# Early-fusion block: the first attention's second pass on wanted query columns, its maxima paced from the plan

**Profiler page.** One profiled execution on the slowest core, in us unless ns is written; L12 is line 12 of the kernel. 1 busy time (PEld: TensorE's weight loads), 2 busy tenths in 40 slices (PEclk: granted clock), 3 DMA queues, 4 the chain that ended last, 5 costly groups with the idle time before them and its releaser, 6 DMA issues. The chain is left out here.

```text
span 1819.8 us, 33869 instructions; the slowest of 8 cores (1779.1 to 1819.8 us)
## 1 busy us (share of the span) xinstructions
PE 1618.1 (89%) x10281; PEld 939.8 (52%) x10281; DVE 1297.5 (71%) x2317; ACT 1055.4 (58%) x2033; POOL 428.8 (24%) x344
## 2 busy tenths in 40 slices
PE   3888879996899999999999779937999999999968
PEld 3666656541233433333432545427788777887522
DVE  6999955466898899999880235415888888889834
ACT  3444444330466666666668323405999999999630
POOL 5666631112001000000000233151431343313111
PEclk9999975555699999999999877766999999999858
DMA  6000002787411100000000000010000000000000
GB/s 65 2 2 2 2 18 54 126 141 125 73 33 36 40 1 1 2 1 1 2 1 1 1 1 6 6 36 1 1 1 1 2 1 1 1 1 1 1 1 10
DMA packets 49310, 36.55 MB, mean 20 GB/s; under 512 B 32397, under 2 KB 44400, under 8 KB 49073
## 3 DMA queue, kind: packets, MB, share of 16 engines
q1 hardware_dynamic: 46466, 28.44, 9.1%
q0 software_dynamic: 2352, 5.93, 1.5%
q10 hardware_dynamic: 320, 0.00, 0.0%
HBM read 21.39 MB, written 12.98 MB: 19 GB/s over the span
## 5 line engine op out<-in xcount | busy, mean ns | idle before, releaser
L918 DVE TENSOR_REDUCE t_mx<-t_ps 128x1 f32<-128x454 f32 (+1 forms) x784 | 452.0, 623 | 68.6 <-PE t_ps L735 51.5
L1031 ACT ACTIVATE rows<-t_ps 128x768 f32<-128x768 f32 (+3 forms) x550 | 363.9, 711 | 153.3 <-PE t_ps L751 147.9
L1574 DVE TENSOR_REDUCE nmx_all<-c_ps 128x1 f32<-128x792 f32 (+1 forms) x416 | 382.9, 977 | 68.2 <-PE c_ps L1484 68.2
L1651 ACT ACTIVATE c_ps<-c_ps,nmx_all 128x792 f32<-128x792 f32 (+1 forms) x416 | 371.4, 904 | 37.2 <-DVE nmx_all L1574 32.9
L1484 PE MATMUL c_ps<-c_stackq,c_stackk 128*128 128x396 f32 (+1 forms) x1664 | 371.9, 361 | 7.5 <-DVE c_stackk L1563 5.1
L1484 PEld LDWEIGHTS c_ps<-c_stackq,c_stackk 128*128 128x128 f32 (+1 forms) x1664 | 277.2, 187 | 68.1 <-issue 60.2
L735 PE MATMUL t_ps<-Ks,Qs 96*128 96x454 bf16 (+1 forms) x784 | 283.3, 382 | 19.8 <-issue 9.3
L751 PE MATMUL t_ps<-Qs,Ks 99*128 99x384 bf16 (+3 forms) x1100 | 244.7, 305 | 8.0 <-ACT rows L1031 3.5
L763 PE MATMUL t_ps<-rows,V 128*17 128x384 f32 (+3 forms) x2200 | 207.5, 447 | 1.3 <-ACT rows L1031 1.3
L735 PEld LDWEIGHTS t_ps<-Ks,Qs 96*128 96x128 bf16 x784 | 70.9, 98 | 187.1 <-issue 170.7
L751 PEld LDWEIGHTS t_ps<-Qs,Ks 99*128 99x128 bf16 (+1 forms) x1100 | 95.7, 99 | 128.5 <-issue 78.1
(11 more groups left out here) (241 smaller groups left out, 1920.9 us busy)
## 6 DMA issues: line engine op xcount, KB each, us to landing
Ks<-k_parts SPq DMA_DIRECT2D x18, 396.0 KB, 13.4
h_rows<-rows SPq DMA_DIRECT2D x6, 768.0 KB, 4.9
XH<-in_x SPq DMA_DIRECT2D x3, 729.0 KB, 13.6
k_parts<-XH SPq DMA_DIRECT2D x3, 612.0 KB
k_parts<-XH SPq DMA_DIRECT2D x3, 576.0 KB
v_rows<-V SPq DMA_DIRECT2D x2, 850.0 KB, 20.7
Qs<-q_parts SPq DMA_DIRECT2D x18, 80.0 KB, 2.8
Qs<-q_parts SPq DMA_DIRECT2D x6, 208.0 KB, 7.5
```

The lines of the kernel that those rows point to most:

```text
L918: dve.tensor_reduce(mx[:, t % 2, h, k:k + 1], pb[:, 5 + n % RING, 0:min(KU, N - k * KU)], AX.X, ALU.max, negate=True).then_inc(mu_free, 1)
L1031: act.activation(prob[0:m, s % 2, 2 * pair:2 * pair + 2, 0:w], pb[0:m, 2 * pair:2 * pair + 2, 0:w], ACT.Exp).then_inc(p_full, 1)
L1574: dve.tensor_reduce(nmx_all[0:w, G, n:n + 1], pb[0:w, r:r + 2, 0:KC], AX.XY, ALU.max, negate=True).then_inc(max_done, 1)
L1651: act.activation(block_of, block_of, ACT.Exp, bias=nmx_all[0:w, G, n:n + 1], accum_out=es_all[0:w, G, n:n + 1]).then_inc(exp_done, 1)
```

**Timings so far.**

- median of 3 runs: 1822.46 us (1822.14 to 1824.9)
- profiled execution, span of the slowest core: 1819.8 us (cores 1779.1 to 1819.8)
- TensorE matmuls busy: 1618.1 us, 89%
- VectorE busy: 1297.5 us, 71%
- ScalarE busy: 1055.4 us, 58%
- unit reductions on VectorE (L918): 784, 452.0 us
- unit matmuls (L735): 784, 283.3 us
- scores of the second pass (L751): 1100, 244.7 us
- exponentials (L1031): 550, 363.9 us
- products with the values (L763): 2200 records, 207.5 us

**Task.**

```python
def _L0_attn_ref(x, W_qkv, b_qkv, W_proj, b_proj):      # x: (4, 3168, 64), normalized
    h, d = (4, 16)
    qkv = jnp.einsum('bnc,oc->bno', x, W_qkv) + b_qkv
    qkv = qkv.reshape(B, N, 3, h, d).transpose(2, 0, 3, 1, 4)
    q, k, v = (qkv[0], qkv[1], qkv[2])
    attn = jnp.einsum('bhnd,bhmd->bhnm', q, k) * SCALE
    attn = jax.nn.softmax(attn, axis=-1)
    out = jnp.einsum('bhnm,bhmd->bhnd', attn, v)
    out = out.transpose(0, 2, 1, 3).reshape(B, N, C)
    return jnp.einsum('bnc,oc->bno', out, W_proj) + b_proj
```

**Modification.** The second pass takes chunks of given widths, 256 and 272 columns for the lists of 528 and 384, 416, 416, 416 for the list of 1632, so only wanted columns are covered: 10 chunks in place of 11, 3216 columns in place of 3584. GpSimd fills the columns that are left over with 1.0. Three tiles (4, 9 and 27) hold only 16 wanted queries each; their first pass has 7 units in place of 28, each of four matmuls of 32 queries, one per head, into four groups of 32 PSUM partitions, with one reduction for all four. Ahead of every chunk a pace is worked out: the largest rate at which any later chunk's needed items would have to be put in to be ready two key steps before that chunk begins. The first chunk now needs two tiles' items before it, and the late query projections lie between earlier units.

```diff
-PACE = 1.19
-CHUNKED = ((3, 2), (2, 3), (3, 3, 3, 2, 2), (3, 2))
+WIDTHS = ((256, 272), (256, 272), (384, 416, 416, 416), (256, 272))
+WIDEST = 416
+LEFT = (4, 9, 27)
+LEFT_ROWS = 32
...
-        prob = rows[:].rearrange("p t a c -> p (t a c)")[:, 0:2 * G0 * QC].rearrange("p (s h n) -> p s h n", s=2, h=G0)
+        prob = rows_all[:, 0:2 * G0 * WIDEST].rearrange("p (s h n) -> p s h n", s=2, h=G0)
...
-        late_unit = lambda n: 60 + 4 * n
+        late_unit = lambda n: 26 + 4 * n
...
+        units_of = lambda t: NU if t in LEFT else UNITS
         for t in range(QT):
-            for j in range(UNITS):
-                if t and j == ROWS_AFTER:
+            for j in range(units_of(t)):
+                if t and j == min(ROWS_AFTER, units_of(t) - 1):
...
+                pool.wait_ge(o_read, 1)
+                for p in range(len(TILES)):
+                    pool.memset(O[:, col0[p] + sum(WIDTHS[p]):col0[p + 1]], 1.0)
...
+                        if t in LEFT:
+                            k0, k1 = j * KU, min((j + 1) * KU, N)
+                            for h in range(G0):
+                                last = pe.matmul(pb[LEFT_ROWS * h:LEFT_ROWS * (h + 1), bank, 0:k1 - k0],
+                                                 Qs[0:ROWS, h, t * P:t * P + LEFT_ROWS], K[0:ROWS, h, k0:k1],
+                                                 start=True, stop=True, tile_position=(0, LEFT_ROWS * h))
+                            last.then_inc(mu_full, 1)
+                            return
...
-                        for h in range(G0):
+                        for h in range(1 if t in LEFT else G0):
                             last = pe.matmul(pb[M0:M0 + 3, bank, h * P:(h + 1) * P], nsp[:, t % 2, h, :], identh[:], start=True, stop=True)
...
-                ready = lambda c: at["rows", (CH_[c][2] + CH_[c][3]) // P - 1, 0] + 1
-                items_to(ready(0))
+                ready = lambda c: at["rows", (CH_[c][2] + CH_[c][3] - 1) // P, 0] + 1
+                begun = [sum(CH_[i][3] for i in range(c)) * NT for c in range(nchunk + 1)]
+                due = [b - 2 * CH_[c - 1][3] for c, b in enumerate(begun)]
+                needed = [ready(c) for c in range(nchunk)] + [len(ITEMS)]
+                items_to(needed[0])
...
-                first = n
                 for c in range(nchunk):
-
-                    items_to(ready(c))
-                    pe.wait_ge(mu_free, ready(c))
+                    pace = max((needed[i] - n) / (due[i] - begun[c]) for i in range(c + 1, nchunk + 1))
+                    first, weight = n, 0
+
+                    items_to(needed[c])
+                    pe.wait_ge(mu_free, needed[c])
                     for s in range(NT):
-                        weight += CH_[c][3] // P
-                        end = first + int(PACE * weight)
+                        weight += CH_[c][3]
+                        end = first + int(pace * weight)
                         for pair in range(2):
                             scores(c, s, pair)
                             items_to(min(n + 1, end))
```

More of the change, by code:

```diff
@@ L462, in stack_parts, with phase_t @@
     sp.wait_ge(s["in"], 48)
-def phase_t(nc, io, XH, hT, Ks, V, Qs, rows, G, consts, eps, later):
+def phase_t(nc, io, XH, hT, Ks, V, Qs, rows_all, G, consts, eps, later):
     with ExitStack() as ctx:
@@ L488, in phase_t @@
         identh = sb("identh", [P, P], BF16)
+        rows = rows_all[:, 0:NT * 2 * C].rearrange("p (t a c) -> p t a c", t=NT, a=2)
         sq = sb("sq", [P, 2, 3, C])
@@ L548, in phase_t @@
             s = SLOT[p] if SLOT[p] is not None else SLOT[0]
-            for size in CHUNKED[p]:
-                CH_.append((Ks[:, s], V[:, s], t * P, size * P))
-                t += size
+            at_col = t * P
+            for w in WIDTHS[p]:
+                CH_.append((Ks[:, s], V[:, s], at_col, w))
+                at_col += w
         nchunk = len(CH_)
@@ L579, in rows_to_dram @@
                 def rows_to_dram(k):
-                    flat = rows[:].rearrange("p t a c -> p t (a c)")
+                    flat = rows.rearrange("p t a c -> p t (a c)")
                     for half, (i, t0, t1) in enumerate(((HALF, 0, 3 * HALF), (per, 3 * HALF, NT - 1))):
@@ L653, in _ @@
                 pool.wait_ge(v_out, 32)
-                pool.wait_ge(pv_done, len(CHUNKED[0]) * NT)
+                pool.wait_ge(pv_done, len(WIDTHS[0]) * NT)
                 for h in range(G0):
@@ L770, in _ @@
                 pe.wait_ge(v_ready, n_ck)
-                n, weight = 0, 0
+                n = 0
                 def items_to(end):
@@ L897, in maxima_step @@
                     else:
-                        dve.wait_ge(mu_free, at["unit", t, UNITS - 1] + 1)
+                        dve.wait_ge(mu_free, at["unit", t, units_of(t) - 1] + 1)
                         wait(dve, n_ready, t - 1)
-                    a, b, parts = nm[:, t % 2, 0], nm[:, t % 2, 1], nsp[:, t % 2]
+                    lots = 1 if t in LEFT else G0
+                    a, b, parts = nm[:, t % 2, 0, 0:lots], nm[:, t % 2, 1, 0:lots], nsp[:, t % 2, 0:lots]
                     if step == 0:
-                        dve.tensor_reduce(a, mx[:, t % 2], AX.X, ALU.min).then_inc(n_own, 1)
+                        dve.tensor_reduce(a, mx[:, t % 2, 0:lots], AX.X, ALU.min).then_inc(n_own, 1)
                     elif step == 1:
@@ L926, in _ @@
                         dve.wait_ge(mu_full, n + 1)
-                        dve.tensor_copy(Qs[M0:M0 + 3, :, t * P:(t + 1) * P],
-                                        pb[M0:M0 + 3, 5 + n % RING, :].rearrange("p (h n) -> p h n", h=G0)).then_inc(mu_free, 1)
+                        each = LEFT_ROWS if t in LEFT else P
+                        dve.tensor_copy(Qs[M0:M0 + 3, :, t * P:t * P + each],
+                                        pb[M0:M0 + 3, 5 + n % RING, 0:G0 * each].rearrange("p (h n) -> p h n", h=G0)).then_inc(mu_free, 1)
                     for m in range(1, len(LATE) + 2):
@@ L1978, in build_program @@
             Qs = part("Qs", [P, G0, QA], BF16)
-            rows = part("rows", [P, NT, 2, C])
+            rows = part("rows", [P, 2 * G0 * WIDEST])
             phase_t(nc, io, XH, hT, Ks, V, Qs, rows, rows_G, consts, eps, later)
```

**After the run.** New time over old: 0.9702, so faster.

The changed kernel took 1765.35 us (median of 4 runs, 1760.9 to 1795.72) beside 1822.3 us before on the same chip: a ratio of 0.9702, 95% interval 0.9668 to 0.9736. The profiled execution took 1760.9 us, with a slowest core (core 4) of 1758.8 us.

What follows compares the result with a forecast made beforehand. TensorE was taken to set the pace where the change acts. Second pass 532 to 496 us (460 + 28 remainder + about 8), 36 saved, plus 15 for the earlier start: -51 us, so 1771 us, range 1748 to 1792.

Steps and rivals of the forecast that it cites:

- the 63 units: Second pass: maxima cut from 784 to 721 units, at 0.14 us an item on TensorE, about 9 us saved.
- columns and steps: Second pass: 3584 to 3216 columns at 0.42 us per 128, 275 to 250 steps at 0.40 us; about 40 us saved.
- the crowding: First chunks of the second pass: 1.43 items per 128 columns make VectorE about as long as TensorE; within a lump of about 8 us.
- one price for an item: Second pass: every item costs at least 0.14 us on TensorE, applied to 717 items before and 683 after.
- The small units: Three small tiles: four matmuls for each of 21 small units, within the lump of about 8 us shared with the first chunks.
- The step that missed on half the cores: Ahead of the second pass: it starts a tile of 28 units earlier, 15 us saved at 0.55 us each.
- The rival, that the denser maxima stall the scores: Early second pass: VectorE fills and scores wait in TensorE's order; 108 us more, about 1880 us; chance of slower 0.04.

**Why the prediction was right, and which of its terms were not.**

**The outcome and its cause.** The kernel went from 1822.3 to 1765.35 us, where 1771 was forecast. The main cause is the second pass: 250 key steps over 3216 columns in place of 275 over 3584, with 63 units fewer beside them. It became 41 us shorter on the cores of both dies (531.8 to 491.1 us on the slower die, 526.5 to 484.8 on the other), where 36 was forecast. The slower die, which sets the time, also spent 12.6 us less ahead of its second pass; the stages behind the first attention differ by 4 us there, within the scatter of its cores (797 to 804 before), which stays unexplained.

**The parts of the second pass, taken apart.** Four kernels lead from the old pass to the new one, on the faster and on the slower die; they ran on different chips, on which the kernel before agreed within 0.2%. The plan's pace alone, with the old widths, took 523.9 and 529.3 us, 2.5 less than before. With the 63 units cut as well, it was 514.8 and 521.5: 8 to 9 us. With the new widths as well, but three tiles still ahead of the first chunk, it was 476.0 and 482.6: 39 us for the columns and steps. With the earlier start too, which is the changed kernel, it was 484.8 and 491.1: 8.5 to 9 us are lost again, since 29 items move from the start into the pass. The forecast took about 40 us for columns and steps and 9 for the 63 units, which came as forecast. It took nothing for the pace, and about 12 us, 4 of it for the 29 items, for what the start pushes into the pass, the crowding and the small units' matmuls together; measured were 8.5 to 9.

**The term that was coarse: one price for an item.** An item is a unit, or the step that puts a tile's maxima under its queries. The forecast charged each of them 0.14 us, its share of TensorE, and put the crowding of VectorE into a lump. The price is right where TensorE is the limit: 0.12 to 0.14 us a unit with the old widths. But with the columns cut and fewer items done ahead, the plan asks for 1.43 to 1.45 items per 128 columns in the first five chunks, and VectorE was busy 38.75 to 39.10 of 40 us there. The fifth chunk, 384 columns wide in each case, took 59.1 us with 100 items (old start), 63.5 with 108 (the changed kernel) and 67.2 with 115 (all 784 units kept): 0.54 us for each item more, which is the 0.55 us of a reduction when VectorE does nothing else (21 in 11.52 us in the kernel before), and nearly four times the forecast's price. Over the whole pass it comes to less, since not every chunk is full: with the new widths and the earlier start the same 63 units were worth 18 to 22 us, 0.29 to 0.35 us each, and the 29 items 0.3 us each.

The Trainium skill, VectorE: DVE Perf Modes, section The perf-mode tier table, has a tensor reduction at the plain rate from any source; the traces agree for the PSUM source used here, 454 elements taking 624 ns and 444 taking 613, about 1.1 ns an element. By that table no other place or type of the scores would have made a reduction faster; here fewer reductions freed VectorE, and no other form of them was tried.

**The small units: cheap, as forecast.** Four matmuls of 32 queries into four column groups took 365 ns each (the median) and ran together: 72 of them, 18 units of the full 454 keys, were busy 6.7 us, 0.37 us a unit, as long as the one matmul that they replace (379 ns). The Trainium skill, TensorEngine Tiling (Array Packing), section Key Properties, says that different tiles can execute in parallel; the trace agrees, with 0.37 us for four. The Trainium skill, on the same page, section PSUM Bottleneck, warns that evacuation may become the limit after such a speedup; here the change also packs four heads into one reduction, and VectorE was the limit of the early chunks all the same.

**The step that missed on half the cores: the start.** The forecast took 15 us off for starting the second pass 28 units earlier. On the slower die the stretch from the first unit to the first exponential fell from 81.4 to 68.8 us; on the other it stayed, 69.4 and 69.5 us. There the late query projections, moved ahead as well, wait in TensorE's order for gathered rows that have not landed: 15.1 us on core 0, with every unit behind them standing still. The kernel waits there for all 13 gathers of the list, though this turn needs four. Core 0 came to this point at about 415.4 us and stood until 430.43; core 7 of the slower die, whose units ran 2.9 us apart just then, came to it only at 425.82 and did not wait (one core of that die, core 6, waited 16.9 us). Moving these projections 12 units back cut the wait on the faster die to 7.3 to 10.0 us and the stretch to 60.2 us.

What the earlier start is worth shows with the old start put back, three tiles ahead of the first chunk: the stretch was 80.2 us on the slower die and 68.1 on the faster, and the second pass 8.5 and 8.8 us shorter. So the earlier start earned some 3 us where the time is set, 11.4 won in the start and 8.5 paid in the second pass, and cost the faster die some 10 us. The whole kernel took 1770.14 us with the old start beside 1765.35; the two ran on different chips, and 3 us is no more than these may differ by. That the gain fell on the die that sets the time was luck: the forecast did not tell the dies apart.

**The rival, that the denser maxima stall the scores,** was put at a loss of about 108 us. With the pace of the plan nothing of that size came: the second pass is 41 us shorter with the 8.5 to 9 us above in it. Scores did wait for items with the constant pace of 1.19: 179 items in four bursts between chunks left ScalarE idle for 105 us, the second pass took 589 us on the slower die and the kernel 1864 us, 2.1% slower than before the change. And the plan's pace with the old widths took 1824.75 us, a ratio of 1.0007 to the kernel before: pacing earns nothing by itself, since at these widths it comes to 1.15 to 1.20 items per 128 columns through most of the pass, the constant that was there. It is what makes the narrower columns affordable.

**What to carry to other kernels.**

Price background work by the engine that is full where it is put: the same unit was worth 0.13 us where TensorE was full and up to 0.54 us in a chunk where VectorE was, because cutting one engine's work moved the limit to the other. When work ahead of a deadline is cut, work out the density that the deadlines ask for and rerun the schedule by it; the same change under the old constant pace was 2.1% slower than no change at all. And when a stage is to start earlier, look for what lands at a fixed time in front of it: on TensorE, whose order is fixed here, one wait put early held all that stood behind it for 15 us. Count also what the earlier start leaves to do later: the 29 items moved out of the start cost 8.5 to 9 us in the second pass.

**What the runs showed of the hardware that was not expected.**

- Between the first unit and the first exponential, the cores of one die were slower in all four profiled kernels with three tiles ahead of the first chunk (78 to 83 us core by core against 68 to 69), whichever die it was on the chip: in the stretch 411 to 426 us of the kernel before, while DMA was busy on both dies, core 0 issued 33 VectorE instructions and core 5 six, 2.2 to 3.4 us apart in place of 0.55. What makes the hop between TensorE and VectorE so long there was not tried and stays open.

```profile
411.00:426.00 15.00, 14.03 (x30) 2.94 (x29) 14.91 (x33) 0.00 (x0) 6.53 (x7) 0.50 1.02 124
```

```profile
411.00:426.00 15.00, 2.67 (x5) 0.52 (x5) 3.49 (x6) 0.00 (x0) 8.48 (x9) 0.50 0.98 145
```

- With bursts of units alone, one matmul to each reduction, TensorE was granted 0.54 of its clock in 720 to 760 us, near the 1.2 GHz level, after 1.00 (2.4 GHz) in the 40 us before. VectorE set the rate of the burst, so the clock's own share of the 98 to 101 us was not separated.
